# Q, K and V of half a chunk: one transfer each to 128 partitions in place of four to 32

## What was changed

The four transfers to 32 partitions each become one to all 128 partitions, for each of Q, K and V of a half. The source is the same four groups of 64 tokens (every second one of eight), and each partition still receives one row of 32 heads by 64 tokens, 8 KB, that is whole in DRAM and in SBUF. The count that the readers wait for falls from twelve transfers to three.

```diff
-LOADS_PER_HALF = 3 * 4 * 16
+LOADS_PER_HALF = 3 * 16
...
             for n, dst in enumerate((q_in, k_in, v_in)):
-                for j in range(4):
-                    src = qkv_dram[chunk, 2 * j + half, n * HID:(n + 1) * HID, :]
-                    sp.dma_start(dst[32 * j:32 * j + 32, half, :, :],
-                                 src.rearrange("(d h) t -> d h t", d=HD)).then_inc(half_in[half], 16)
+                src = qkv_dram[chunk, half::2, n * HID:(n + 1) * HID, :].rearrange("j (d h) t -> j d (h t)", d=HD)
+                sp.dma_start(dst[:, half, :, :].rearrange("p h t -> p (h t)"), src).then_inc(half_in[half], 16)
```

## What the kernel has to compute

```python
x = L0_attn_x                      # (2, 1024, 1024) f32: 2048 tokens of 1024
# attention: each token attends over its own 32 heads of 32 channels
q, k, v = ((x @ W.T + b).reshape(B, S, 32, 32) for W, b in ((Wq, bq), (Wk, bk), (Wv, bv)))
scores = jnp.einsum('bshd,bsgd->bshg', q, k) * inv_sqrt_d
scores = jnp.where(scores > 0.001, scores, -jnp.inf)
attn = jax.nn.softmax(scores, axis=-1)
out = jnp.einsum('bshg,bsgd->bshd', attn, v).reshape(B, S, Hd) @ Wo.T + bo
x = layernorm(x + out)
# feed-forward of 2752: ternary weights, silu(gate) * up, truncated to int8 twice
x = layernorm(x + ffn(x))
```

## Where the time went without the edit

| quantity | before |
|---|---|
| median of three runs | 2022.28 us (2021.46 to 2024.93) |
| profiled execution: own time, span | 2019.73 us, 2017.9 us |
| PE (TensorE matmul) busy | 1955.0 us, 97% of the span |
| VectorE, ScalarE, GpSimd busy | 1357.1, 975.8, 160.8 us |
| Q, K, V loads, issue to landing (median) | 6.8, 9.7, 12.4 us; 32 transfers of 256 KB each |
| first and last issue of a Q load | 148.0 and 601.3 us |

### One profiled run, no edit

How to read it: one execution, slowest core, us unless ns; L and a number is a source line. 1 busy time by engine, 2 the same in 40 slices (tenths; PEclk the granted TensorE clock), 3 DMA queues, 4 the chain that set the end, 5 groups by cost and what they waited for, 6 DMA issues and landing times.

```text
span 2017.9 us, 29082 instructions
## 1 busy us (share of the span) xinstructions
PE 1955.0 (97%) x10376; PEld 1591.7 (79%) x10376; DVE 1357.1 (67%) x1879; ACT 975.8 (48%) x1278; POOL 160.8 (8%) x92
## 2 busy tenths in 40 slices
PE   8999999999998999899999999999799999999997
PEld 6878888788877778778888888888688888888885
DVE  3234676576677876787777777566877777776446
ACT  4235565566666752544444445223744444445222
POOL 0001211111113322000000002000000000002000
PEclk9999999999999999999999999999999999999998
DMA  6459469669678459311111113654411111114222
GB/s 203 142 185 259 132 179 232 190 180 234 187 204 220 156 164 295 115 63 42 62 42 61 62 42 94 222 162 158 149 60 62 43 61 62 42 42 159 75 73 90
DMA packets 211151, 262.61 MB, mean 130 GB/s; under 512 B 107792, under 2 KB 165264, under 8 KB 207120
## 3 DMA queue, kind: packets, MB, share of 16 engines
q1 hardware_dynamic: 211088, 261.77, 42.8%
HBM read 198.82 MB, written 62.91 MB: 130 GB/s over the span
## 4 chain that ended last, share of the span: by engine, by line
PE 82%; DVE 6%; SPq 4%; DMA 4%; issue 2%; ACT 2%; ACTq 0%; DVEq 0%; POOL 0%
PE bank L2077 40%; PE tile_ps L860 23%; PE bank L2118 16%; PE bank L1163 1%; DMA w_raw<-in_w_qkv 1%; DMA x1t_scratch<-x_tok 1%; SPq L412 1%; PE pv_ps L883 1%; DMA v_in<-qkv_scratch 1%; PE scores_ps L872 1%; SPq L385 1%; DVE v_diag L736 1%; SPq L1183 1%; SPq L402 1%; DVE x_lo L721 1%
## 5 line engine op out<-in xcount | busy, mean ns | idle before, releaser
L860 PE MATMUL tile_ps<-x_hi,w_hi 128*128 128x512 f32 x768 | 302.5, 394 | 9.7 <-DVE x_lo L721 9.5
L860 PE MATMUL tile_ps<-x_lo,w_hi 128*128 128x512 f32 x768 | 299.5, 390 | 0.0
L860 PE MATMUL tile_ps<-x_hi,w_lo 128*128 128x512 f32 x768 | 299.4, 390 | 0.0
L726 DVE TENSOR_TENSOR w_lo<-w_raw,w_hi 128x1024 fp32r<-128x1024 f32 x96 | 126.0, 1312 | 232.3 <-ACT w_hi L584 231.2
L2118 PE MATMUL bank<-inner,down_hi 128*128 128x512 f32 x704 | 226.8, 394 | 1.4 <-DVE down_lo L1675 1.4
L2118 PE MATMUL bank<-inner,down_lo 128*128 128x512 f32 x672 | 215.3, 391 | 0.0
L2077 PE MATMUL bank<-s_hi,t_hi 128*128 128x512 f32 x504 | 199.8, 396 | 7.2 <-issue 3.7
L2077 PE MATMUL bank<-s_hi,t_lo 128*128 128x512 f32 x504 | 198.2, 393 | 0.0
L2077 PE MATMUL bank<-s_lo,t_hi 128*128 128x512 f32 x504 | 196.7, 390 | 0.0
L860 PEld LDWEIGHTS tile_ps<-x_hi,w_hi 128*128 128x128 f32 x768 | 144.5, 188 | 44.7 <-DVE w_lo L726 7.9
L860 PEld LDWEIGHTS tile_ps<-x_hi,w_lo 128*128 128x128 f32 x768 | 144.4, 188 | 30.5
(11 more groups left out here) (175 smaller groups left out, 3722.8 us busy)
## 6 DMA issues: line engine op xcount, KB each, us to landing
w_raw<-in_w_qkv SPq DMA_DIRECT2D x96, 512.0 KB, 4.0
pair_raw<-in_w_gu SPq DMA_DIRECT2D x84, 512.0 KB, 4.3
qkv_scratch<-stage SPq DMA_DIRECT2D x96, 256.0 KB, 3.0
down_raw<-in_w_d SPq DMA_DIRECT2D x32, 704.0 KB, 4.2
q_in<-qkv_scratch SPq DMA_DIRECT2D x32, 256.0 KB, 6.8
k_in<-qkv_scratch SPq DMA_DIRECT2D x32, 256.0 KB, 9.7
v_in<-qkv_scratch SPq DMA_DIRECT2D x32, 256.0 KB, 12.4
o_scratch<-o_out SPq DMA_DIRECT2D x16, 512.0 KB, 7.4
```

The costliest lines, as they stand in the source:

```text
L726: nc.vector.tensor_tensor(w_lo[s][:], w_raw[s][:], w_hi[s][:].bitcast(F32), ALU.subtract).then_inc(w_ready[s], 1)
L860: last = nc.tensor.matmul(tile_ps[s][:], w[s][:, k, :], x[:, k, :], start=(k == 0 and n == 0), stop=(k == KT - 1 and n == 2))
```

## Expected

TensorE was taken to bound the kernel, with only the last chunk's loads exposed; 1.5 us of idle time, 1.7 us of clock and 1.3 us from earlier X loads made 4.5 us, or 2017.8 us, range 2013.5 to 2021.5.

## On the chip

Run time went up by 7.8%.

The changed kernel takes 2179.85 us (median of four runs, 2178.58 to 2181.55) against 2021.87 us for the kernel before: a ratio of 1.0781 with a 95% interval of 1.0766 to 1.0796. It is 158 us slower, where 4.5 us faster was forecast.

What follows compares the result with a forecast made beforehand.

Steps and rivals of the forecast that it cites:

- hides the loads of the first three chunks: Chunks 0 to 2: TensorE stays busy for all 10 us around 450 us, so nothing can be won there.
- only the last chunk's loads to be exposed: Last chunk: its first half should land some 4.6 us earlier and its second some 9 us.
- the 329 GB/s at which the attention's input X was loaded: Q, K, V loads: at X's rate instead of 222 GB/s, half a chunk needs about 9.6 us instead of 14.2.
- That 128 partitions load faster than 32: Q, K, V loads: one transfer filling 128 partitions instead of 32 moves 329 GB/s instead of 222.
- the rival for no change: Q, K, V loads: reading the scratch sets the 222 GB/s; 2022 us, chance 0.40 for within 0.2%.
- The forecast gain of 4.5 us: Last chunk: 1.5 us of TensorE idle time, 1.7 us of clock and 1.3 us from earlier X loads.
- TensorE's idle time at 610 to 620 us: Last chunk's first half: of 3.0 us idle, half is won, 1.5 us.
- its clock there and in the next 10 us: Last chunk: the granted clock no longer falls to 0.93 and 0.90, giving back 0.7 + 1.0 = 1.7 us.
- The strongest way to a slower time: Last chunk's first half: a quarter slower, landing 4.7 us later, TensorE waits; about 2027 us, chance 0.05 for slower.

## Afterwards

### Why the prediction was wrong

The main cause: the changed loads run on 4 of the 16 DMA engines. Their source is four groups of 64 tokens, taken from every second place of the scratch, with 32 rows in each, so the outermost dimension of the transfer is 4 and not 128, and four engines carry it. While such a load runs alone the DMA share is 0.25, four packets are in flight at a time and 106 GB/s flow; the four transfers to 32 partitions that it replaces kept all sixteen engines busy at 222 GB/s. With two groups outermost the share was 0.13, the rate 53 GB/s and the time 2405 us (one run); with the scratch laid out so that the 128 rows stand at one stride, the same single transfers had a share of 1.01, 419 GB/s, and the kernel took 2013 us.

The Trainium skill states this in "DMA: Bandwidth & Descriptors", section "Why a DMA increments its semaphore by 16 and not by 1": a transfer runs on the largest number of engines, up to 16, that divides the slowest dimension of both sides. The traces agree, with shares of 0.25 and 0.13 for 4 and 2.

Point by point:

- The forecast took it that TensorE bounds the kernel and hides the loads of the first three chunks. Nearly true of the kernel before (with the 128 rows at one stride the projections ended only 1.7 us sooner, one trace each), but carried over without warrant. A half of 3.1 MB at 106 GB/s takes some 30 us by itself, and the slack of those chunks does not cover that. The three loads cost 120.4 of the 158.9 us by which the span grew.
- It took only the last chunk's loads to be exposed. That holds for a small gain alone. Slower loads were exposed in all four chunks, the last one with 35.4 us.
- It gave one transfer to 128 partitions the 329 GB/s at which the attention's input X was loaded. This is the step that failed: the changed loads moved 106 GB/s. The rate was borrowed from a load whose outermost dimension is its 128 rows. The diff shows the other case: its source is arranged as "j d (h t)" with four j at a stride of two groups. Both loads fill 128 partitions with long whole rows (16 KB for X, 8 KB here); what decides is the outermost dimension, since the same rows of 8 KB moved 419 GB/s once that was 128.
- That 128 partitions load faster than 32 was the reason of the forecast, and it is right. With the four transfers and the new scratch the kernel took 2021.03 us, with one transfer 2012.95 us. This also answers the rival for no change, that reading the scratch and not the 32 partitions sets the 222 GB/s: the scratch was read at 419 GB/s. The forecast gain of 4.5 us was too small rather than too large: loads moved 419 GB/s where 329 were reckoned with. With the new scratch and one transfer TensorE's idle time at 610 to 620 us was 0.79 us, against 3.02 us in the kernel before, and its clock there and in the next 10 us 1.00, against 0.93 and 0.90. The Trainium skill, "SBUF — State Buffer", section "Door 1: The DMA port swizzle", has partitions 0 to 31 on half of the ports of SBUF, with about 218 GB/s at most; the traces show 220 and 222 GB/s with every engine busy, a little more than that.
- The strongest way to a slower time, 2027 us, was that one large transfer spreads worse over the engines. The right mechanism, with the wrong size and a chance of 0.05 for any slower time. It was priced as a quarter less rate, in one wait of the last chunk. In fact the rate was halved, and the loss came at both halves of all four chunks.

Why half the rate costs so much: the load takes others with it. At the first half GpSimd waits for the load (30.0 us in chunk 1), ScalarE waits in program order for GpSimd (23.6 us) and in that time evacuates no tile and splits no weights. VectorE waits for that split, and TensorE for a turn of the attention output that VectorE has behind it (19.0 us). At the second half ScalarE waits 22.8 us for a tile's store, which stands behind the load in the same queue (TensorE, in turn, 16.2 us); the issue of a weight load takes 20.18 us there. Over the whole attention part ScalarE's idle time before it places K grew from 17.8 to 97.6 us, of which the trace puts 10.7 and 70.9 us down to the packing of Q; its waits for tile stores grew from 17.8 to 80.7 us, and TensorE's for the turned output from 9.9 to 79.9 us. In all TensorE stands idle for 137.5 us more, and its matmuls take 21.4 us longer, with a granted clock of 0.50 behind each of the eight long stops.

In the trace the four long stops of TensorE at first halves add up to 75.5 us and the four at second halves to 64.9 us. What either stall would cost by itself stays open: no run had one of them without the other.

### What to carry to other kernels

Before several transfers are merged into one, read the outermost dimension of both sides of the merged transfer: if rows of several blocks can't be walked at one stride, the block count stands outermost, and here four blocks left four DMA engines at work and two blocks two. Lay the scratch out so that the partitions of a load follow each other at one stride, and then merge; here that turned a loss of 158 us into a gain of 9. In the trace, a DMA share of 0.25 while data is waited for, with a usual rate for each busy engine, is the mark of such a transfer.

### What the runs showed of the hardware

- A busy DMA engine moved 26.5 GB/s with four or two of them at work (106 and 53 GB/s) and 26 GB/s with all sixteen loading 128 partitions (419 GB/s), but 14 GB/s with all sixteen loading 32 partitions at a time (225 GB/s). A packet of 8 KB took 0.31 us in the first three cases and 0.61 us in the last. Loads to 32 partitions thus show a full DMA share at half the rate, so a share near 1.0 doesn't mean that the engines run at their best.
- Four engines loading 128 partitions were worth half of sixteen loading 32 (106 against 222 GB/s).
- Loads hold up what is issued behind them in the same queue, the more the slower they are. The longest issue of a weight load took 26.37 us with loads on four engines, 7.48 us with sixteen engines loading 32 partitions at a time, and 3.92 us with sixteen loading 128; that of a tile's store, 0.43 us when the queue is free, took 10.24, 7.19 and 2.39 us.
